# A Mamba and mixture-of-experts block on one core: rows added into the output by DMA, states kept by ScalarE, logits made token by token, and the causal convolution of all chunks but the first made by TensorE with diagonal matrices

## What was changed

- The partial sums and the expert outputs' own rows are gone. The shared expert's sum with x is stored straight into `out`; GpSimd's indirect DMAs add each expert row into `out`, skipping empty slots by a row number out of bounds, and one accumulating DMA for each chunk adds the Mamba rows. The tile's rows carry their weight as one more column, and ScalarE multiplies by it when it copies a tile out. ScalarE, no longer VectorE, empties the side bank after the output projection.
- ScalarE, no longer GpSimd, copies the state at a chunk's end, and the scan waits for the copy of three groups back.
- The logits are made with the tokens as rows, without the turn through ScalarE. GpSimd zeroes the slot table only after the transposed rows of all chunks are stored.
- For chunks 1 to 7 ScalarE makes four diagonal matrices of the taps for each 128 channels, and TensorE makes the convolution with four matmuls in the side bank; VectorE's taps stay for chunk 0 alone. The projection that feeds it is made one chunk earlier, in steps 25 to 28 of the chunk before.

The diff, cut to its core:

```diff
@@ -64,14 +64,13 @@
...
-    part = dram("partial_sums", [NC, P, NT * DM])
-    ROW = DM + 1
+    ROW = DM + 2
+    RN, RW = DM, DM + 1
+    NOWHERE = float(2 * B * L)
...
-    TRASH = 2 * ST
...
-    y_rows = dram("expert_outputs", [TRASH + TOPK * B * L, DM])
...
-    yr = y_rows[TRASH:TRASH + TOPK * B * L, :].rearrange("(k c t p) d -> k c p t d", k=TOPK, t=NT, p=P)
+    out_rows = out.rearrange("b l d -> (b l) d")
@@ -280,11 +272,11 @@
...
-            side += [("out", c - 1, 0), ("out", c - 1, 1)] * (c > 0)
-            side += [("inx", c + 1, j) for j in range(ND)] * (c < NC - 1)
+            side += [("out", c - 1, 0), ("out", c - 1, 1)] * (c > 0) + [("inx", 1, j) for j in range(ND)] * (c == 0)
+            side += [("conv", c + 1, j) for j in range(ND)] * (c < NC - 1)
...
-            side += [("dt", c + 1, 1)] * (c < NC - 1)
+            side += [("dt", c + 1, 1)] * (c < NC - 1) + [("inx", c + 2, j) for j in range(ND)] * (c < NC - 2)
@@ -363,15 +348,13 @@
...
-            partc = part.rearrange("c p (t d) -> c p t d", d=DM)
...
-                sp.dma_start(xa[:, 0, :, :], xc[c]).then_inc(s_xa[0], 16)
+                sp.dma_start(xa[:, 0, :, :], xc[c]).then_inc(s_xa, 16)
...
-                sp.dma_start(partc[c], xa[:, 0, :, :]).then_inc(s_xst, 16)
+                sp.dma_start(outc[c], xa[:, 0, :, :]).then_inc(s_xst, 16)
@@ -467,44 +451,10 @@
...
-                if r == 10 and c > 0:
-                    sp.wait_ge(s_sv, after("out", c - 1, 1))
-                    sp.dma_start(partc[c - 1], xa[:, 1, :, :]).then_inc(s_pst, 16)
-                elif r == 20:
-                    sp.wait_ge(s_xst, (c + 1) * 16)
-                    at_least(sp, s_pst, c * 16)
-                    sp.dma_start(xa[:, 1, :, :], partc[c]).then_inc(s_xa[1], 16)
-                    if c + 2 < NC:
-                        load_xnT(c + 2)
+                if r == 20 and c + 2 < NC:
+                    load_xnT(c + 2)
...
-            sp.dma_start(xa[:, 0, :, :], partc[0]).then_inc(s_xa[0], 16)
-            sp.wait_ge(s_sv, after("out", NC - 1, 1))
-            sp.dma_start(partc[NC - 1], xa[:, 1, :, :]).then_inc(s_pst, 16)
-            sp.wait_ge(s_pst, NC * 16)
-            def load_sums(src, c, parity):
-                sp.dma_start(xa[:, parity, :, :], src[bass.ds(c, 1)]
-                             .rearrange("a p t d -> (a p) t d")).then_inc(s_xa[parity], 16)
-            def store_sums(dst, c, parity, stored):
-                sp.dma_start(dst[bass.ds(c, 1)].rearrange("a p t d -> (a p) t d"), xa[:, parity, :, :])\
-                    .then_inc(s_pst, 16)
-                sp.wait_ge(s_pst, stored * 16)
-                plain(sp)
-            load_sums(partc, 1, 1)
-            plain(sp)
-            with sp.Fori(0, NC // 2 - 1) as turn:
-                for q in range(2):
-                    c = turn * 2 + q
-                    sp.wait_ge(s_ga, c + 1 + CR)
-                    plain(sp)
-                    store_sums(outc, c, q, c + 1 + NC)
-                    load_sums(partc, c + 2, q)
-            for q in range(2):
-                sp.wait_ge(s_ga, NC - 2 + q + 1 + CR)
-                store_sums(outc, NC - 2 + q, q, 2 * NC - 1 + q)
@@ -520,18 +470,14 @@
...
             def logits(c):
                 pe.wait_ge(s_xnT, (c + 1) * KM)
-                at_least(pe, s_lgTc, c - 1)
                 src = xnT[c] if c < 2 else xn_early[c % 2]
-                for m in range(KM):
-                    mm = pe.matmul(fh[c % 2][0:E, :], gw[:, m, :], src[:, m, :], start=(m == 0), stop=(m == KM - 1))
-                mm.then_inc(s_lgT, 1)
-            def turn_logits(c):
-                pe.wait_ge(s_lgTc, c + 1)
                 for t in range(NT):
-                    mm = pe.matmul(fh[2][:, (c * NT + t) * E:(c * NT + t + 1) * E], lgT[c % 2][:, t * P:(t + 1) * P],
-                                   ident[0:E, 0:E], start=True, stop=True)
+                    at = (c * NT + t) * E
+                    for m in range(KM):
+                        mm = pe.matmul(fh[2][:, at:at + E], src[:, m, t * P:(t + 1) * P], gw[:, m, :],
+                                       start=(m == 0), stop=(m == KM - 1))
                 mm.then_inc(s_lgf, 1)
@@ -587,6 +533,16 @@
...
+            def convolve(c, j):
+                enter("conv", c, j)
+                pe.wait_ge(s_halo, c + 1)
+                pe.wait_ge(s_cd, (c - 1) * ND + j + 1)
+                for k in range(TAPS):
+                    mm = pe.matmul(po[:, :], cdiag[:, k, :], xr[:, j, k:k + TC],
+                                   start=(k == 0), stop=(k == TAPS - 1))
+                mm.then_inc(s_sf, 1)
             def gate_project(c, i):
@@ -745,8 +697,12 @@
...
+                elif r in (4, 5, 6, 7):
+                    in_project(1, r - 4)
...
-                    in_project(c + 1, r - 8)
+                    convolve(c + 1, r - 8)
+                elif r in (25, 26, 27, 28) and c + 2 < NC:
+                    in_project(c + 2, r - 25)
@@ -807,29 +763,45 @@
...
-            def copy_logits(c):
-                sa.wait_ge(s_lgT, c + 1)
-                at_least(sa, s_lgf, c - 1)
-                sa.activation(lgT[c % 2], fh[c % 2][0:E, :], ACT.Copy).then_inc(s_lgTc, 1)
             def exp_and_log():
...
                 sa.wait_ge(s_halo, c + 1)
-                if c < 2:
-                    sa.wait_ge(s_xrs[c], 32)
-                    sa.wait_ge(s_T, 2 * c + 2)
-                sa.activation(xr[:, j, HALO:], po[:, :], ACT.Copy)
+                if c == 0:
+                    sa.wait_ge(s_xrs[0], 32)
+                    sa.wait_ge(s_T, 2)
+                copied = sa.activation(xr[:, j, HALO:], po[:, :], ACT.Copy)
+                if c == 0:
+                    sa.activation(U[0][:, j, :], po[:, :], ACT.Identity, scale=cw[:, j, HALO:TAPS],
+                                  bias=cb[:, j:j + 1]).then_inc(s_sv, 1)
+                else:
+                    copied.then_inc(s_sv, 1)
+            def diagonals(c, j):
+                if c > 1 or j:
+                    sa.wait_ge(s_sf, after("conv", c if j else c - 1, j - 1 if j else ND - 1))
+                for k in range(TAPS):
+                    e = sa.activation(cdiag[:, k, :], ident[:, :], ACT.Copy, scale=cw[:, j, k:k + 1])
+                e.then_inc(s_cd, 1)
+            def take_conv(c, j):
+                sa.wait_ge(s_sf, after("conv", c, j))
...
                 at_least(sa, s_du, (c - 1) * ND)
-                sa.activation(U[c % 2][:, j, :], po[:, :], ACT.Identity, scale=cw[:, j, HALO:TAPS],
-                              bias=cb[:, j:j + 1]).then_inc(s_sv, 1)
+                if c == 1:
+                    sa.wait_ge(s_xrs[1], 32)
+                    sa.wait_ge(s_T, 4)
+                sa.activation(U[c % 2][:, j, :], po[:, :], ACT.Identity, bias=cb[:, j:j + 1]).then_inc(s_sv, 1)
             def silu_u(c, j):
-                sa.wait_ge(s_tap, c * ND * HALO + (5, 6, 11, 12)[j])
+                if c == 0:
+                    sa.wait_ge(s_tap, (5, 6, 11, 12)[j])
+                else:
+                    sa.wait_ge(s_sv, after("conv", c, j))
                 sa.activation(U[c % 2][:, j, :], U[c % 2][:, j, :], ACT.Silu).then_inc(s_u, 1)
@@ -895,6 +867,12 @@
...
+            def keep(q):
+                c, p, g, d, k = place(q)
+                at = d * N + g * NS
+                sa.wait_ge(s_h, 2 * q + 2)
+                sa.activation(state[:, at:at + NS], h[q % 3][:, :, TC - 1], ACT.Copy).then_inc(s_st, 1)
             def copy_rowsT(i):
@@ -920,8 +898,22 @@
...
-                sa.activation(ys[i % 2][:, :, :], fh[0][:, :].rearrange("p (t d) -> p t d", d=DM), ACT.Copy)\
-                    .then_inc(s_my, 1)
+                sa.wait_ge(s_ow, i + 1)
+                for t in range(NST):
+                    e = sa.activation(ys[i % 2][:, t, :], fh[0][:, t * DM:(t + 1) * DM], ACT.Copy,
+                                      scale=ow[i % 4][:, t:t + 1])
+                e.then_inc(s_my, 1)
+            def take_row_weights(i):
+                sa.wait_ge(s_mx[i % 2], (i // 2 + 1) * 16)
+                at_least(sa, s_my, i - 3)
+                sa.activation(ow[i % 4][:, :], xs[i % 2][:, :, RW], ACT.Copy).then_inc(s_ow, 1)
+            def take_out(c, half):
+                sa.wait_ge(s_sf, after("out", c, half))
+                at_least(sa, s_pst, c * 16)
+                sa.activation(xa[:, 1, 2 * half:2 * half + 2, :], po[:, :].rearrange("p (t d) -> p t d", d=DM),
+                              ACT.Copy).then_inc(s_sv, 1)
@@ -932,22 +924,19 @@
...
-                if turn == 0 and k == 0 and j == 0:
-                    sa.wait_ge(s_const, NCONST)
...
-                sa.activation(stage[j][:, :, DM], rows_of[:, lo:lo + NT], ACT.Copy).then_inc(s_row, 1)
+                if k == 0:
+                    sa.activation(stage[j][:, :, RN], rows_of[:, lo:lo + NT], ACT.Copy).then_inc(s_row, 1)
+                sa.activation(stage[j][:, :, RW], wk[:, lo:lo + NT], ACT.Copy).then_inc(s_row, 1)
...
```

(152 more changed lines are left out.)

## The computation

```python
xn = _layernorm(x)
x_, res = split(xn @ W_in, [512])                    # per sequence
x_conv = silu(causal_depthwise_conv(x_, conv_w, 4 taps) + conv_b)
delta, Bm, Cm = split(x_conv @ W_x, [64, 80])
delta = softplus(delta @ W_dt + b_dt)
state = exp(delta * A) * state + delta * Bm * x_conv     # a scan over the 2048 tokens, 16 states
y = (sum_n state * Cm + x_conv * D) * silu(res)
mamba = y @ W_out

scores = softmax(xn @ gate_w.T)
w, idx = top_k(scores, 3); w = w / sum(w)
expert_e(t) = (gelu(g) * xh * mult[e]) @ fc2[e].T + fc2_b[e]    # xh, g = split(t @ fc1[e].T + fc1_b[e])
out = x + mamba + sum_k w_k * expert_idx_k(xn) + shared_expert(xn)
```

## Where the time went without the edit

| | before |
|---|---|
| median of 3 runs | 1437.11 us (1432.99 to 1438.25) |
| the profiled execution | 1434.13 us, span 1432.3 us |
| TensorE (PE) busy | 1149.4 us (80%) |
| VectorE (DVE) busy | 1307.1 us (91%) |
| ScalarE (ACT) busy | 942.7 us (66%) |
| GpSimd (POOL) busy | 934.0 us (65%) |
| mean granted TensorE clock | 0.932 of full |

### Profiler output for the unedited kernel

The page is one execution under the profiler, slowest core; times in us unless marked ns, Lnnn a source line. Parts: engine busy times, 40 slices in busy tenths (PEclk is TensorE's granted clock), DMA queues, the critical chain, the costliest instruction groups (busy, mean ns, idle before and its releaser), DMA issues.

```text
span 1432.3 us, 19565 instructions
## 1 busy us (share of the span) xinstructions
PE 1149.4 (80%) x5708; PEld 858.1 (60%) x5708; DVE 1307.1 (91%) x1773; ACT 942.7 (66%) x1478; POOL 934.0 (65%) x694
## 2 busy tenths in 40 slices
PE   2754899699898988799889978897989897979720
PEld 1322565366655767687677766676768676868610
DVE  6279999989999999999999999999899999999656
ACT  1344475553655688888888789878887888879300
POOL 3003699988995667766677677776777777677700
PEclk9876999999999999999999999999999999999865
DMA  9971456674574566676667567665765676577398
GB/s 344 421 281 45 138 161 217 202 234 151 187 225 153 184 211 218 203 229 212 217 224 232 183 210 255 215 194 194 258 209 210 190 248 211 197 268 233 121 301 285
DMA packets 125640, 310.52 MB, mean 217 GB/s; under 512 B 14096, under 2 KB 59296, under 8 KB 125408
## 3 DMA queue, kind: packets, MB, share of 16 engines
q1 hardware_dynamic: 98848, 248.35, 53.6%
q0 software_dynamic: 13152, 45.22, 8.0%
q10 hardware_dynamic: 13536, 15.73, 3.2%
HBM read 243.59 MB, written 65.65 MB: 216 GB/s over the span
## 4 chain that ended last, share of the span: by engine, by line
PE 25%; DVE 23%; issue 19%; POOL 15%; ACT 9%; DMA 6%; DVEq 1%; POOLq 0%; SPq 0%; ACTq 0%
POOL scanbuf L1107 11%; DVE scanbuf L1174 7%; DVE y L1163 6%; PE y L694 4%; PE fh L653 4%; PE fh L572 3%; POOL slot_inputs L1091 3%; PE fh L564 3%; PE po L597 2%; ACT scanbuf L895 2%; ACT L816 2%; PE po L635 2%; DMA xn_rows<-region 2%; DVE region L1184 2%; PE po L606 2%
## 5 line engine op out<-in xcount | busy, mean ns | idle before, releaser
L1107 POOL TENSOR_TENSOR scanbuf<-scanbuf,spreadbuf 128x1024 f32<-128x1024 f32 x256 | 603.0, 2356 | 263.2 <-DVE y L1163 249.4
L1174 DVE TENSOR_TENSOR_SCAN scanbuf<-scanbuf,state,y 128x512 f32<-128x512 f32 x384 | 468.2, 1258 | 0.0
L895 ACT ACTIVATE scanbuf<-region,am 128x512 f32<-128x512 f32 x512 | 340.0, 715 | 153.0 <-DVE scanbuf L1174 103.9
L1163 DVE TENSOR_TENSOR y<-region,spreadbuf 128x512 f32<-128x512 f32 x512 | 356.2, 738 | 0.0
L694 PE MATMUL y<-ident,scanbuf 128*128 128x128 f32 x2048 | 277.3, 280 | 74.2 <-POOL scanbuf L1107 74.0
L694 PEld LDWEIGHTS y<-ident,scanbuf 128*128 128x128 f32 x2048 | 238.8, 144 | 123.5 <-POOL scanbuf L1107 100.3
L653 PE MATMUL fh<-moebuf,wp 128*128 128x256 f32 x992 | 248.3, 395 | 32.2 <-ACT moebuf L901 30.1
L653 PEld LDWEIGHTS fh<-moebuf,wp 128*128 128x128 f32 x992 | 188.5, 197 | 83.5 <-ACT moebuf L901 40.5
L1113 POOL DMA_INDIRECT expert_outputs<-moebuf,iy x124 | 157.8, 1273 | 24.5 <-issue 18.2
L1174 DVE TENSOR_TENSOR_SCAN scanbuf<-scanbuf,y 128x512 f32<-128x512 f32 x128 | 148.4, 1198 | 0.3 <-ACT scanbuf L895 0.3
L1091 POOL DMA_INDIRECT slot_inputs<-moebuf,slot x96 | 114.0, 1187 | 22.6 <-issue 22.3
(11 more groups left out here) (135 smaller groups left out, 1432.7 us busy)
## 6 DMA issues: line engine op xcount, KB each, us to landing
spreadbuf<-bc_rows SPq DMA_DIRECT2D x256, 512.0 KB, 4.9
wp<-in_packs SPq DMA_DIRECT2D x62, 514.0 KB, 5.4
moebuf<-slot_inputs SPq DMA_DIRECT2D x62, 257.0 KB, 5.4
wp<-in_packs SPq DMA_DIRECT2D x62, 257.0 KB, 4.9
slot_inputs<-gatedbuf POOLq DMA_DIRECT2D x17, 899.5 KB, 28.9
region<-expert_outputs ACTq DMA_DIRECT2D x24, 512.0 KB, 5.9
partial_sums<-xa SPq DMA_DIRECT2D x16, 512.0 KB, 6.4
xa<-partial_sums SPq DMA_DIRECT2D x16, 512.0 KB, 5.1
```

The costliest lines, as they stand in the source:

```text
L895: e = sa.activation(dA[q % DAR][:, i, :], delta[:, d, :], ACT.Exp, scale=am[:, at:at + 1])
L1107: gp.tensor_tensor(hC[q % 3], h[q % 3], Cb[k % 2], ALU.mult).then_inc(s_hC, 1)
L1163: dv.tensor_tensor(dBu[i][:, :], du[:, d, :], Bb[k % 2][:, i, :], ALU.mult).then_inc(s_dBu, 1)
L1174: dv.tensor_tensor_scan(h[q % 3][:, i, :], dA[q % DAR][:, i, :], dBu[i][:, :], 0.0 if first else state[:, at:at + 1], ALU.mult, ALU.add).t ...
```

## On the chip

| | before | changed |
|---|---|---|
| median | 1435.05 us (1432.14 to 1438.25, 4 runs) | 1401.78 us (1401.56 to 1403.55, 4 runs) |
| the profiled execution, its span | 1434.13 us, 1432.3 us | 1401.84 us, 1399.9 us |

A forecast was written before the change was run, and what follows sets the result against it. The prediction took VectorE, busy 197.7 of 200 us, as the limit between front and end. It summed 1437 - 25 (front) - 50 (end) - 24 (loop) = 1338 us, range 1303 to 1372.

The forecast's parts named there:

- the loop: Between front and end: VectorE, busy 197.7 of 200 us, is the limit; it loses 74 us, of which 24 are saved.
- the front: Start of the kernel: 22 us from a row store's wait behind slot-table zeroing, a few from the logits; 25 us saved.
- the end: From 1370.64 us on: about 62 us of partial-sum gather, weighting and reload go, 12 us come in; 50 us saved.
- 24 of the 74 us: In the loop: VectorE loses 63.5 us of taps and 10.8 of additions; late decays let 24 reach the end.
- TensorE's own term: In the loop: TensorE, at 175.8 of 200 us busy, gains about 10.
- way to the other side: ScalarE's copies and order delay each step 0.5 us, GpSimd blocked on accumulations: 130 us given back, 1445 us; slower 0.03.

## Looking back

### Why the prediction missed: two stretches right, the loop wrong in sign

**The cause of what was measured.** The changed kernel takes 1402 us where before took 1435: the front (up to the first scan's end) and the end (behind the last scan) give 77 us back, and the loop between them takes 45 of them away. The loop is longer because the convolution loads TensorE in steps where it had no room, so that VectorE waits for it, and because the accumulating DMAs make GpSimd late, whose products then hold VectorE's instructions up. With the convolution given back to VectorE the kernel took 1378.9 us, 23 us less, and its loop was 27 us shorter. With that, and with expert and Mamba rows written instead of added (so that the output lacks both sums), it took 1343.7 us, another 35 us less, 28 of them in the loop. Together the loop came down by 54.5 us, more than the 45 that it had lost.

**The front was right.** The forecast was 25 us: 22 because a store of the normalised rows waited behind the zeroing of the slot table, the rest from logits made without their turn through ScalarE. The first scan ends 22.9 us earlier, and the rows' stores land in 5.2 us at the median instead of 34.0. Other kernels with the same front came to 96.6 to 104.6 us against 101.3, so the size holds to some 5 us, and no run took the two parts apart.

**The end was right.** The forecast was 50 us for the gather and reload of partial sums; the stretch behind the last scan fell from 85.8 to 31.5 us, by 54.3.

**The loop's limit was read from a mean, and this is the step that failed.** The forecast took VectorE as the limit from 197.7 of 200 busy us, gave TensorE room from its 175.8, and let 24 of the 74 us taken off VectorE reach the end. Instead VectorE's busy time in the loop fell by 36 us, and its idle time rose by 81, from 32 to 113. Cut by steps, the kernel before has TensorE busy in 13.6 of the 13.7 us of steps 8 to 10, and all the time in steps 5 to 9; most of its idle time lies in steps 13 to 16 and 25 to 31. The convolution went into steps 8 to 11. So taking taps off VectorE there freed an engine that now waits: its waits for TensorE at the expert products grew from 11.0 to 43.8 us and at the gates from 0.5 to 18.3 us (440 to 1210 us). No run made the convolution in steps where TensorE has idle time, so that how much lies in the place and how much in the added work was not measured.

**TensorE's own term was mis-sized.** The forecast put the convolution at about 10 us in each 200, which is 61 us for the 112 matmuls of the loop, some 0.55 us each. In fp32 each matmul of 512 columns stands in the trace as two instructions of 0.43 us, and a convolution of four takes 3.45 us, 13.8 us a chunk, 97 us in all. (TensorE's busy time, in which overlapping ends count once, rose by 82 us in the loop.) The trace of before showed it: a projection of two matmuls, which had these steps before, stands there as four instructions and 1.72 us. TensorE's stream in such a step so grew from some 4.3 us (0.87 for the state sum, 1.72 for the projection, 1.73 for an expert's matmuls) to 6.0 us and more, where VectorE is busy for 3.8 to 4.4. With two of the four matmuls left out, and every diagonal still made, the kernel took 1369.8 us, 32 us less, 27 of them in the loop.

**The accumulating DMAs were given no price in the sum.** The forecast named GpSimd blocked on landing accumulations only as part of its way to the other side, and left them out of the 1338. They cost twice. A scatter that adds and the product behind it take GpSimd 4.25 us together, 3.71 where the scatter writes: 0.54 us, 67 us for the 124 scatters. And a chunk's Mamba rows land in 9.0 us at the median and 14.8 at most, while the next scatter waits: three times in the changed kernel, up to 8.2 us and 18 us in all. Little of it shows while TensorE is the late one: with only the scatters writing plainly the kernel took 1396.6 us, with only the Mamba rows aside 1392.1 us, 5 and 10 us less. With the convolution gone from TensorE the same cost is 35 us, 28 in the loop. The last chunk, which makes no convolution for a next one, shows it alone: 135.7 us before, 147.9 in the changed kernel, 148.6 with the convolution given back, 135.1 with plain writes too. How the cost divides between scatters and Mamba rows, and between the additions and the waits that they need, was not measured, nor was the convolution on TensorE beside plain writes of both.

**The closeness of 1343.7 to 1338 is no proof of the forecast.** That kernel still has VectorE add the taps, 63 us of work that the forecast had counted as gone, and it leaves the expert and Mamba sums out. And that 24 of the 74 us would reach the end was forecast without a working.

**How GpSimd's lateness reaches VectorE** was seen in the changed kernel: two drives of the scan on VectorE, each with two inputs in SBUF, took 2.13 us instead of 1.29 beside a GpSimd product that had begun 2.0 us earlier, and ended 1.2 us after it. With the taps back on VectorE two drives took 4.41 us, and again ended 1.2 us after the product. The Trainium skill, "SBUF — State Buffer", section "SBUF: two separate sides", says that a VectorE instruction with two SBUF inputs and a GpSimd instruction that reads SBUF take one pair of ports as an exclusive lock, for the whole instruction; the trace agrees, as the 1.2 us from the product's end to theirs are about what two drives take (1.29 us). In the second case the first drive's recorded start lies 0.3 us before the product's, so the trace does not tell which came first there. With plain writes and the taps on VectorE the same VectorE work took 35 us less busy time in the loop than with additions (1178.9 and 1214.3 us), 23 of them in the drives. The waits between the additions can't just be dropped: the Trainium skill, "DMA: Bandwidth & Descriptors", section "Rules for kernel authors", states that another write to the same bytes that lands within an accumulating DMA is lost. No run here tried that.

**The way to the other side was wrong in its main part.** It had the scan held by ScalarE's state copies, three groups back, at 0.5 us a step. The copies take 193 ns each, 37 us in all as forecast, the scans wait for them 5.1 us in the whole execution, and with them back on GpSimd the kernel took 1398.8 us, 3 us less. Nor does its time of 1445 us come out of its terms: 1338 and 130 are 1468. ScalarE was busy 173.6 of 200 us, not 188, because the loop ran more slowly and because it took on 75 us in the loop, not 100; the diagonals took 389 ns each, twice the 193 ns assumed, and still were not the main delay.

### What to carry to other kernels

Before work is moved to an engine, cut its busy time by the steps in which the work will run, not by a mean over the loop: here TensorE had 0.1 us free in the 13.7 us of three steps, in a stretch with 24 us free in 200. Take the price from the same form in the trace, and count the instructions that stand for one matmul. An accumulating DMA is to be priced on the engine that issues it, from its start to the end of the instruction behind it, and in its landing time where others must wait for it. Two late engines hide each other, so that taking back one alone understates it: the three one by one gave 23, 5 and 10 us, together 58.

### What the runs showed of the hardware that had not been expected

- An indirect DMA of 128 rows that adds is recorded on GpSimd with 1848 ns, one that writes with 1253 to 1273 ns. A GpSimd product right behind it is recorded with about 2.95 us instead of 2.35, but starts 0.56 us before the scatter's record ends. The pair takes 4.25 us instead of 3.71: adding up the two means would count the same half microsecond twice.
- A state copy of 128x2 on GpSimd beside accumulating scatters is recorded with 723 ns at the mean (440 to 1210 us), and with 299 ns in the kernel before. It is largely the same overlap: behind a scatter the copy's record starts 0.59 us before the scatter's ends.
- An accumulating write of 512 KB from GpSimd's queue lands in 9.0 us at the median. The same rows written plainly from that queue land in 6.7 us (5.6 with the scatters plain as well), and plain stores of the same size from SyncE's queue in the changed kernel in 6.4 us.
